# A three-layer graph network in one launch: the last pass takes its column chunks as 512, 330 and 512, with a sixth raw buffer

### What is the reference?

```python
def _gc(x, adj, W, b):
    return adj @ (x @ W) + b
h = jnp.maximum(_layernorm(x), 0.0)
h = relu(_gc(h, adj, W1, b1))      # 512 -> 1024
h = relu(_gc(h, adj, W2, b2))      # 1024 -> 1024
return x + _gc(h, adj, W3, b3)     # 1024 -> 512
```

### What was edited?

The last pass walks its chunks as 0, 2, 1, that is 512, 330 and 512 columns. `extra3` has two buffers in place of three, and the 2 KB per partition in front of the old raw ring become raw buffer 0, which is used from the last pass on; until then the buffers 1 to 5 are the old five. ScalarE's wait on `g_stored[0]` before an `extra3` cut goes, and SyncE has that wait before the first load into buffer 0. In the first part of the second pass the two loads of the first leftover operand (X11), and those of the second (X12), come one place later in the list.

```diff
-        self.cuts = self.lows = self.raws = self.slots = self.tails = 0
-        self.raw_user = [None] * RAW
+        self.cuts = self.lows = self.slots = self.tails = 0
+        self.raws, self.first_raw = 1, 1
+        self.raw_user = [None] * (RAW + 1)
...
-        before = self.raw_user[j.raw % RAW]
+        before = self.raw_user[j.raw]
         j.raw_freed = before
-        self.raw_user[j.raw % RAW] = j
-        self.raws += 1
+        self.raw_user[j.raw] = j
+        self.raws = self.raws + 1 if self.raws < RAW else self.first_raw
...
             if part == 0:
-                extra = [lambda: None, lambda: load_extra(X11)] + [lambda: None] * 4 + [lambda: load_extra(X12)]
+                extra = [lambda: None] * 2 + [lambda: load_extra(X11)] + [lambda: None] * 4 + [lambda: load_extra(X12)]
...
     def pass3(late):
         at["rotation"] = 2
+        p.first_raw = 0
         ends, w3_end = [], p.groups[-1].done[-1]
-        for c in range(CHUNKS):
+        for c in (0, 2, 1):
...
-                        n = 7 * c + part
-                        k.part, k.pair = part, n % 3
-                        k.place_freed = ("group", ends[n - 3] if n > 2 else w3_end)
+                        n = len(ends)
+                        k.part, k.pair = part, n % 2
+                        k.place_freed = ("group", ends[n - 2] if n > 1 else w3_end)
...
-    extra3 = place("extra3", [P, 3, 2, QUARTER], F32R, PAIRS * ROW)
+    extra3 = place("extra3", [P, 2, 2, QUARTER], F32R, PAIRS * ROW)
...
-    raw = place("raw", [P, RAW, BANK], F32, raw_at)
+    raw = place("raw", [P, RAW + 1, BANK], F32, raw_at - BANK * 4)
...
-                elif r >= RAW - 2:
-                    sp.wait_ge(stage_stored[r - RAW + STAGES], 16 * CHUNKS)
+                elif r == 0:
+                    sp.wait_ge(g_stored[0], plan.stored["g", 0])
+                elif r >= RAW - 1:
+                    sp.wait_ge(stage_stored[r - RAW - 1 + STAGES], 16 * CHUNKS)
...
-                if j.kind == "extra3":
-                    act.wait_ge(g_stored[0], plan.stored["g", 0])
```

More of the change, by code:

```diff
@@ L699, in gcn_kernel @@
     raw_at = PAIRS * ROW + 12 * F
-    raw = place("raw", [P, RAW, BANK], F32, raw_at)
+    raw = place("raw", [P, RAW + 1, BANK], F32, raw_at - BANK * 4)
+    assert raw_at - BANK * 4 == PAIRS * ROW + 2 * 2 * QUARTER * 4
     ring_at = raw_at + RAW * BANK * 4
@@ L744, in stage @@
     def stage(s):
-        return (stage_a, stage_b, raw[:, RAW - 2:RAW, :])[s // 3][:, s % 3, :]
+        return (stage_a, stage_b, raw[:, RAW - 1:RAW + 1, :])[s // 3][:, s % 3, :]
     def columns(half, c):
@@ L787, in gcn_kernel @@
         stage_stored = [sem(f"stage_stored{i}") for i in range(STAGES)]
-        raw_in = [sem(f"raw_in{r}") for r in range(RAW)]
+        raw_in = [sem(f"raw_in{r}") for r in range(RAW + 1)]
         hi_done = sem("hi_done")
@@ L837, in cut_tile @@
         def cut_tile(j):
-            src = hold[:, HOLD[j.part], j.pair, :] if j.raw is None else raw[:, j.raw % RAW, :]
+            src = hold[:, HOLD[j.part], j.pair, :] if j.raw is None else raw[:, j.raw, :]
             if j.kind == "s":
@@ L1009, in load @@
                     return
-                r = j.raw % RAW
+                r = j.raw
                 if j.raw_freed is not None:
                     wait_cut(sp, j.raw_freed)
-                elif r >= RAW - 2:
-                    sp.wait_ge(stage_stored[r - RAW + STAGES], 16 * CHUNKS)
+                elif r == 0:
+                    sp.wait_ge(g_stored[0], plan.stored["g", 0])
+                elif r >= RAW - 1:
+                    sp.wait_ge(stage_stored[r - RAW - 1 + STAGES], 16 * CHUNKS)
                 if j.kind == "h1":
@@ L1168, in cut @@
                 else:
-                    act.wait_ge(raw_in[j.raw % RAW], j.raw_count)
+                    act.wait_ge(raw_in[j.raw], j.raw_count)
                 if j.place_freed:
```

### What did one profiled run look like?

One profiled execution on the slowest core, in us unless ns is written; L12 is line 12 of the kernel. 1 busy time (PEld: TensorE's weight loads), 2 busy tenths in 40 slices (PEclk: granted clock), 3 DMA queues, 4 the chain that ended last, 5 costly groups with the idle time before them and its releaser, 6 DMA issues.

```text
span 1583.3 us, 21103 instructions
## 1 busy us (share of the span) xinstructions
PE 1572.2 (99%) x7638; PEld 1353.4 (85%) x7638; DVE 866.4 (55%) x1360; ACT 644.3 (41%) x1145; POOL 527.9 (33%) x488
## 2 busy tenths in 40 slices
PE   9999999999999999999999999999999999999998
PEld 7888889988878898989898989888898888888898
DVE  8983433255443556353545444864565547666666
ACT  5442222234343423233333333543454446555454
POOL 5864544336665444000000003574202333121302
PEclk9999999999999999999999999999999999999999
DMA  6966657554687888454656567783554458798887
GB/s 241 337 197 235 215 182 222 178 163 151 199 275 243 281 284 283 125 174 117 204 154 217 172 207 233 263 268 115 173 144 110 104 148 268 238 318 269 270 250 225
DMA packets 211091, 334.52 MB, mean 211 GB/s; under 512 B 25608, under 2 KB 96896, under 8 KB 210988
## 3 DMA queue, kind: packets, MB, share of 16 engines
q1 hardware_dynamic: 171484, 239.78, 48.8%
q0 software_dynamic: 15680, 55.31, 10.5%
q10 hardware_dynamic: 23824, 38.10, 6.9%
HBM read 243.75 MB, written 89.36 MB: 210 GB/s over the span
## 4 chain that ended last, share of the span: by engine, by line
PE 91%; DMA 4%; DVE 3%; ACT 1%; ACTq 0%; issue 0%; DVEq 0%; SPq 0%
PE ps L1814 29%; PE ps L1815 29%; PE ps L1816 29%; DVE ring L1445 2%; DMA raw<-adjT 1%; PE ps L1904 1%; PE ps L1903 1%; DMA raw<-HX 1%; DMA raw<-TS 1%; ACT ring L1196 0%; DVE pair_buf L1487 0%; ACT pair_buf L1241 0%; DMA raw<-adjX 0%; PE ps L1852 0%; ACTq L900 0%
## 5 line engine op out<-in xcount | busy, mean ns | idle before, releaser
L1445 DVE TENSOR_TENSOR ring<-raw,ring 128x512 fp32r<-128x512 f32 (+1 forms) x522 | 372.6, 729 | 414.4 <-ACT ring L1196 412.5
L1196 ACT CAST ring<-raw 128x512 fp32r<-128x512 f32 (+1 forms) x564 | 319.5, 576 | 495.2 <-PE ps L1816 350.5
L1814 PE MATMUL ps<-slots,still 128*128 128x512 f32 (+1 forms) x504 | 183.5, 364 | 1.6 <-DVE still L1393 1.1
L1815 PE MATMUL ps<-slots,still 128*128 128x512 f32 (+1 forms) x504 | 183.3, 364 | 0.0
L1816 PE MATMUL ps<-slots,still 128*128 128x512 f32 (+1 forms) x504 | 183.3, 364 | 0.0
L1814 PE MATMUL ps<-ring,even 128*128 128x512 f32 (+1 forms) x480 | 175.4, 365 | 2.1 <-DVE ring L1445 2.1
L1815 PE MATMUL ps<-ring,even 128*128 128x512 f32 (+1 forms) x480 | 175.3, 365 | 0.0
L1816 PE MATMUL ps<-ring,even 128*128 128x512 f32 (+1 forms) x480 | 175.1, 365 | 0.0
L1814 PE MATMUL ps<-ring,S 128*128 128x512 f32 (+1 forms) x420 | 154.2, 367 | 2.6 <-DVE ring L1445 2.4
L1815 PE MATMUL ps<-ring,S 128*128 128x512 f32 (+1 forms) x420 | 152.9, 364 | 0.0
L1816 PE MATMUL ps<-ring,S 128*128 128x512 f32 (+1 forms) x420 | 152.9, 364 | 0.0
(11 more groups left out here) (160 smaller groups left out, 3016.8 us busy)
## 6 DMA issues: line engine op xcount, KB each, us to landing
raw<-TS SPq DMA_DIRECT2D x160, 256.0 KB, 3.2
raw<-adjT SPq DMA_DIRECT2D x122, 256.0 KB, 3.8
raw<-adjT SPq DMA_DIRECT2D x41, 512.0 KB, 4.6
TS<-made SPq DMA_DIRECT2D x20, 1024.0 KB, 6.5
raw<-TS SPq DMA_DIRECT2D x80, 165.0 KB, 2.5
raw<-HS SPq DMA_DIRECT2D x50, 256.0 KB, 2.9
raw<-P SPq DMA_DIRECT2D x44, 256.0 KB, 4.0
HS<-pair_buf POOLq DMA_DIRECT2D x20, 512.0 KB, 4.6
```

The lines of the kernel that those rows point to most:

```text
L1196: act.copy(hi, src).then_inc(hi_done, 1)
L1445: dve.tensor_tensor(lo, src, hi.bitcast(F32), ALU.subtract).then_inc(lo_done, 1)
L1814: pe.matmul(out, st_hi, mv_hi, start=start, stop=False)
L1815: pe.matmul(out, st_hi, mv_lo, start=False, stop=False)
```

### How long did it take before?

| | |
|---|---|
| median of 3 runs | 1590.32 us (1589.25 to 1590.51) |
| profiled execution, its own time | 1585.07 us |
| its span | 1583.3 us |
| TensorE busy | 1572.2 us (99%) |
| VectorE, ScalarE, GpSimd busy | 866.4, 644.3, 527.9 us |
| mean DMA rate | 211 GB/s |
| chain that ended last | TensorE 91%, DMA 4%, VectorE 3%, ScalarE 1% |

### Faster or slower?

The kernel needs nearly the same time, 0.28% less.

The kernel with the change takes 1584.76 us (median of nine runs, 1582.32 to 1588.14) against 1589.27 us before (nine runs, 1587.63 to 1590.51): a ratio of 0.9972, 95% interval 0.9962 to 0.9982, or 4.5 us less. The forecast was 1588.1 us, in a range of 1585.6 to 1590.8 us, with 0.60 on "within 0.2%". Part of the distance is the starting point: the forecast was counted from 1590.32 us, the median of the first three runs, and nine runs of the same kernel give 1589.27 us.

A forecast was written before the change was run, and what follows sets the result against it. The prediction took TensorE to bound the last pass, losing time where it lacks a tile. -2.7 us for the sixth buffer and +0.5 us for the end summed to -2.2 us, 1588.1 us, with 1585.6 to 1590.8 us 8 times in 10.

The forecast's parts named there:

- The loss in the narrow chunk is 5.5 us: Last pass, 330-column chunk: 27 matmuls missing in the three worst windows, 4.1 us, some 5.5 us with the smaller gaps.
- The sixth buffer wins back half of it, -2.7 us: Last pass, narrow chunk: look-ahead of six tiles instead of five removes about half of the 5.5 us, -2.7 us.
- The narrow chunk in the middle costs only the wider end of the kernel, +0.5 us: End of last pass: 512-column last matmul, longer drain and larger last store, together +0.5 us; moving the chunk gives nearly nothing.
- Its tiles, drains and stores are the same: Narrow chunk of the last pass: the reason given that it keeps its own starvation wherever it stands.
- The later leftover loads in the second pass count nothing: Second pass: first leftover tile loads later, three moving tiles go ahead; the stall near 441 us isn't behind it, so nothing.
- Two buffers in place of three for the leftover operands: Leftover operands: two buffers still leave a full group of 9 us to fill one; no cost in the sum.
- The prediction's rival, that the DMA engines and not the look-ahead are the limit: Last pass: DMA engines 0.85 and 0.92 busy, sixth buffer gives nothing, wider end leaves 1591.0 us; no separate chance given.
- The sum: Whole kernel: -2.7 us for the sixth buffer and +0.5 us for the end give -2.2 us, 1588.1 us.

### Why was the prediction right in its main mechanism, and wrong in its sizes and in the price of the order?

**What makes the kernel faster.** The sixth raw buffer, which lets SyncE issue each load of the last pass one tile earlier. Alone it brings the kernel from 1589.11 to 1582.15 us (ratio 0.9957, interval 0.9945 to 0.9970). With only its use taken away again, the time is back at 1589.90 us, where the kernel before took 1589.08 us. The prediction named this mechanism.

Why one buffer does so much can be estimated. In the narrow chunk (the one of 330 columns) a group of 64 matmuls at 0.152 us lasts 9.7 us and takes 12 loads, one each 0.8 us. Five buffers give a load about 4.0 us from its issue to the end of its cut, six give 4.8 us. The two steps of the cut take about 1.0 us of it (0.47 us on ScalarE, 0.50 on VectorE), so some 3.0 or 3.8 us are left for issue and landing. The two kinds of moving tile landed in 2.9 and 3.3 us (medians over that chunk) in the kernel before, at or above the 3.0 us, and in 3.1 and 3.5 us with the sixth buffer alone, below the 3.8 us. This fits that one buffer more takes away not a part of the starvation but, with the narrow chunk last, all of it. It is an estimate from medians, and no run varied the landing times.

The Trainium skill, page "DMA: Bandwidth & Descriptors", section "Anatomy of one DMA", gives a fixed part of about 2.0 us plus bytes over 436 GB/s for a transfer of GpSimd's path, mostly the receipt of the last byte; for 165 KB that is an estimate of 2.4 us. These loads go by SyncE's queue, and the median of the 80 `TS` tiles of this size over the whole kernel before is 2.5 us, close to it; at the pace of the narrow chunk the medians run from 2.9 us in the kernel before to 4.5 us for the last tiles of the chunk in the changed kernel, and the measurement decides.

**The loss in the narrow chunk is 5.5 us: too small.** The prediction counted the missing matmuls in one trace. For that trace the count was fair: its chunk took 72.8 us, 5.0 us more than the 67.8 us that six buffers reach. But it was the smallest loss of its kind; three other traces with five buffers and the chunk last show 75.0, 76.0 and 75.6 us, a loss of 7 to 8 us. There was a warning: the profiled execution took 1585.07 us and the median was 1590.32 us, so 5 us of ordinary time weren't in the trace that was being read. A second trace of the same kernel had a span 5.3 us longer, and 2.2 us of that lay in this chunk.

**The sixth buffer wins back half of it, -2.7 us: wrong, and this is the main miss.** The half had no row behind it. In both traces with six buffers and the chunk last, TensorE idles less than 0.1 us in it. The term was sized at -2.7 us and measured -7.0 us.

**The narrow chunk in the middle costs only the wider end of the kernel, +0.5 us: wrong.** The wider end was right by itself: from the start of the last drain to the end of the span it is 4.02 us, and 3.44 us before. It was also right that with five buffers the chunk starves as much in the middle, 75.6 us. But the order alone takes 1591.90 us against 1589.11 (ratio 1.0019, 1.0011 to 1.0028), 2.8 us by the medians. Of this about 1 us may be TensorE's clock (an estimate): its mean is under 1.0 in nine of the eleven runs with the order alone, and in five of the 21 of the kernel before beside them, and such a stretch at the lower clock costs about 2 us. In the changed kernel, undoing the order gives 1583.82 us, 1.7 us better by the ratios, but with overlapping intervals. "Its tiles, drains and stores are the same" was true and not enough: the prediction left out what stands behind the chunk. With six buffers the narrow chunk takes 70.6 to 71.3 us in the middle and 67.8 to 68.8 us at the end. Behind it stands a seam at which the changed kernel idles 2.18 us, with a tile landing after 6.65 us under DMA engines that are 0.99 busy. In a kernel that loads only 128 of the 512 columns of the tiles behind the seam, and so leaves part of the product out, this stall was gone. So it comes from the following chunk's traffic meeting the narrow chunk's; still that kernel took 1585.65 us, no less than the 1584.76 us of the changed one. Why the narrow chunk itself runs 2 to 3 us longer in the middle, also in that run, is open; most of it lies in the last of its seven groups, 11.8 to 12.1 us there and 9.7 to 10.4 us at the end.

The Trainium skill, page "Trainium Kernel Development and Optimization", section "Key Constraints", says that the queues of SyncE, ScalarE and GpSimd all run on the same 16 DMA engines and interleave. The traces fit this, but don't show it: with more work queued behind the chunk, the landings of its own last ten `adjT` tiles have a median of 4.5 us in the changed kernel, and 3.8 us where nothing follows; yet with the first loads of the following chunk at a quarter of their bytes it is still 4.4 us.

**The later leftover loads in the second pass count nothing: right.** Alone they measured 1589.32 us against 1589.11. The first traces of the two kernels differ by 2.4 us there, but that difference goes with TensorE's clock and not with these loads (last section). Two buffers in place of three for the leftover operands were rightly put at nothing too: with them and five raw buffers the kernel took 1589.90 us against 1589.08 (ratio 1.0003, 0.9994 to 1.0012).

**The prediction's rival, that the DMA engines and not the look-ahead are the limit, so that the sixth buffer gives nothing: refuted at the end of the kernel.** With six buffers the same bytes moved in 67.8 us with no stall. In the middle, with more behind it, it may hold in part; no run shows it.

**The sum.** -7.0 us for the buffer and +2.8 us for the order, where the prediction had -2.7 and +0.5. Two errors of opposite sign left a forecast of -2.2 us against the -4.5 us measured. That it came as near as that was luck, and no sign that the terms were right.

### What carries over to other kernels?

Where a stage runs at a fixed pace through a ring of load buffers, compare the ring's length in time (buffers times the interval of loads, less the time of the cuts) with the landing time of that very stage. If the two lie within one interval of each other, one buffer more can take away the whole stall and not a share of it, as here.

Before missing work is counted in a trace, set the profiled execution's time against the timed runs. If it lies below all of them, the usual loss may be larger: here it was 7 to 8 us where the trace showed 5.

A stage is not the same stage when another stands behind it. Here the chunk that consumes fastest did better last, where nothing behind it asks for loads; that is one kernel, and the cause is shown only for the stall at the seam.

A change with several parts is worth taking apart. The sixth buffer alone, with the old order, took 1582.15 us against the 1584.76 us of the whole change: the new order gave back 1.7 to 2.8 of the 7.0 us.

### What did the runs show of the hardware that wasn't expected?

In the opening of the second pass TensorE runs dry between 440 and 447 us in all ten traces, for 1.4 to 2.3 us (in one of them twice, for 1.0 and 2.1 us). In four of them the granted clock falls afterwards, with the early and with the later leftover loads. The windows of the kernel before, where it falls, and of the kernel with the sixth buffer alone, where it doesn't (busy us, matmuls, clock, DMA share, GB/s):

```profile
440.00:445.00 5.00, 2.88 (x13) 1.00 0.62 210
445.00:450.00 5.00, 5.00 (x16) 0.66 0.97 318
```

```profile
440.00:445.00 5.00, 3.96 (x18) 1.00 0.63 202
445.00:450.00 5.00, 4.66 (x21) 1.00 0.91 292
```

A mean of 0.66 is a stretch partly at 1.2 GHz in place of 2.4 GHz, and costs 0.34 of 5 us, 1.7 us (an estimate). The stretch from the first even to the first odd matmul takes 81.3, 82.5, 81.4 and 81.3 us where the clock falls, and 78.8 to 79.8 us in the other six: about 2 us that come and go with the same code in this stretch. Of the five traces with the early loads three show the fall, of the five with the later loads one. The four executions with the fall have a mean granted clock of 0.999 over the kernel, the other six 1.0. Of the 51 timed runs of the kernel before that stood beside the experiments 13 lie below 1.0, and 9 of the 11 with the order alone; why so many of these is open. The Trainium skill, page "TensorE: Matmul & The Clock Gate", section "Part 1: The HAM clock gate", names the two levels and says that the gate follows how busy the engine has lately been; the traces agree in that the fall comes each time behind a stall. The stalls right before a fall were 2.1 to 2.3 us; those of 1.4 to 2.1 us in the other six traces brought none.
